# Rows of a group dealt out by partition, four neighbouring rows to each, in a graph attention and GRU kernel

### What does this kernel compute?

```python
def layer0(h, adj, weight, att_weight):          # 4 heads of 32
    wh = (h @ weight).reshape(n, 4, 32)
    logit_parent, logit_child = wh . att_weight[:, :32], wh . att_weight[:, 32:]
    e = leaky_relu(logit_parent[:, None] + logit_child[None], 0.2)
    att = softmax(where(adj > 0, e, -9e15), axis=1)
    return (att applied to wh).reshape(n, 128)

def layer1(states, adj, W_msg, b_msg, W_ih, W_hh, b_ih, b_hh):
    msg = relu((adj @ states) @ W_msg.T + b_msg)
    return gru_cell(msg, states, W_ih, W_hh, b_ih, b_hh)

h = relu(layernorm(x));  x = x + layer0(h, adj, ...)
h = relu(layernorm(x));  x = x + layer1(h, adj, ...)
```

### Which lines change?

A group still has the same 512 rows. Before, its tile t held rows 128t to 128t+127, a row a partition; now partition p holds rows 4p to 4p+3, and tile t takes row 4p+t of each. The loads of x, the stores of both tables and of the output, one a group or more as before, so find four rows (2 KB, or 2112 B in the first table) side by side in memory for each partition, and the buffers they leave from are laid out without gaps. The loads of adj still have 16 KB a row, with the rows of one load 128 KB apart in place of 32 KB. Constants that turn a place in a tile into a row number follow. The branch for dense inputs follows as well and is left out below.

```diff
@@ -73,10 +73,13 @@
         wh_table = nc.dram_tensor("wh_table", [N, TW], F32, kind="Internal").ap()
         g_table = nc.dram_tensor("g_table", [N, D], F32, kind="Internal").ap()
         adj_values = adj.rearrange("i (j o) -> (i j) o", o=1)
-        x_rows = x.rearrange("(t p) d -> p t d", p=P)
-        out_rows = out.rearrange("(t p) d -> p t d", p=P)
-        wh_rows = wh_table.rearrange("(t p) d -> p t d", p=P)
-        g_rows = g_table.rearrange("(t p) d -> p t d", p=P)
+
+        def by_group(a):
+            return a.rearrange("(q p t) d -> p q t d", p=P, t=G)
+
+        x_rows, out_rows, adj_rows = by_group(x), by_group(out), by_group(adj)
+        wh_rows = by_group(wh_table)
+        g_rows = by_group(g_table)
 
 
         x1 = sb("x1", [P, T, D])
...
         epsc = sb("epsc", [P, 1])
-        g_buf = t_buf
+        g_buf = t_buf[:].rearrange("p a g c -> p a (g c)")[:, :, 0:G * D].rearrange("p a (g d) -> p a g d", g=G)
 
         st0 = sb("st0", [P, T, 6])
...
         edges_first = ind[:, IND, :].bitcast(F32).rearrange("p (b k d) -> p b k d", b=4, k=G)
-        t_bufs = [rows_in[:, n % 2, :, n // 2, :] for n in range(TBUFS)]
+        rows_flat = rows_in[:].rearrange("p a g k c -> p (a g k c)")
+        t_bufs = [rows_flat[:, n * G * TW:(n + 1) * G * TW].rearrange("p (g c) -> p g c", g=G) for n in range(TBUFS)]
 
...
                 def load(tile, half, slot):
                     a, b = CUT[half], CUT[half + 1]
-                    sp.dma_start(adj_in[:, slot, 0:b - a], adj[bass.ds(tile * P, P), a:b]).then_inc(adj_sem[slot], 16)
+                    sp.dma_start(adj_in[:, slot, 0:b - a], adj_rows[:, tile // G, tile % G, a:b]).then_inc(adj_sem[slot], 16)
 
                 for c in range(0, T // XC, 2):
-                    sp.dma_start(x1[:, c * XC:(c + 1) * XC, :], x_rows[:, c * XC:(c + 1) * XC, :]).then_inc(x_in[c], 16)
+                    sp.dma_start(x1[:, c * XC:(c + 1) * XC, :].rearrange("p (q t) d -> p q t d", t=G), x_rows[:, c * XC // G:(c + 1) * XC // G]).then_inc(x_in[c], 16)
                 for n in range(SLOTS):
                     load(n // 2, n % 2, n)
                 for n in range(SLOTS, 2 * T):
@@ -474,7 +482,7 @@
                 with sp.If(general < 1):
                     for q in range(NG):
                         sp.wait_ge(fin_done, q + 1)
-                        sp.dma_start(out_rows[:, q * G:(q + 1) * G, :], fin[:, q % 2]).then_inc(out_done[q % 2], 16)
+                        sp.dma_start(out_rows[:, q], fin[:, q % 2]).then_inc(out_done[q % 2], 16)
...
                     pool.wait_ge(table_rows, q + 1)
-                    pool.dma_start(wh_rows[:, tiles(q * G), :], t_bufs[q % TBUFS]).then_inc(table_out[q % TBUFS], 16)
+                    pool.dma_start(wh_rows[:, q], t_bufs[q % TBUFS]).then_inc(table_out[q % TBUFS], 16)
                 for n in range(TBUFS):
                     pool.wait_ge(table_out[n], 16 * ((NG - 1 - n) // TBUFS + 1))
                 rows(0)
...
                 for c in range(1, T // XC, 2):
-                    act.dma_start(x1[:, c * XC:(c + 1) * XC, :], x_rows[:, c * XC:(c + 1) * XC, :]).then_inc(x_in[c], 16)
+                    act.dma_start(x1[:, c * XC:(c + 1) * XC, :].rearrange("p (q t) d -> p q t d", t=G), x_rows[:, c * XC // G:(c + 1) * XC // G]).then_inc(x_in[c], 16)
 
                 def deviation0(c):
                     act.wait_ge(var_done, c + 1)
...
-                    nc.scalar.copy(g_buf[:, par, :, 0:D], ps_tr).then_inc(g_copied, 1)
+                    nc.scalar.copy(g_buf[:, par], ps_tr).then_inc(g_copied, 1)
                     act.wait_ge(g_copied, s + 1)
-                    act.dma_start(g_rows[:, tiles(s * G), :], g_buf[:, par, :, 0:D]).then_inc(g_out[par], 16)
+                    act.dma_start(g_rows[:, s], g_buf[:, par]).then_inc(g_out[par], 16)
 
...
                 link(V.tensor_copy(idx_r[32:33, :], scratch[32:33, :]))
                 for t in range(G):
-                    V.tensor_scalar(iota1[:, t * P:(t + 1) * P], iota[:], float(t * P + 1), None, ALU.add)
+                    V.tensor_scalar(iota1[:, t * P:(t + 1) * P], iota[:], float(G), float(t + 1), ALU.mult, ALU.add)
                 V.memset(ones_f[:], 1.0)
...
-                V.tensor_scalar(wrap[:], iota1[:, 0:P], pid_low[:, 0:1], 2.0, ALU.subtract, ALU.is_equal)
+                V.tensor_scalar(wrap[:], iota[:], pid_low[:, 0:1], 1.0, ALU.subtract, ALU.is_equal)
...
                 for t in range(G):
                     V.tensor_copy(send[:, t, K - 1:K], pid1[:])
-                    ins = V.tensor_scalar(send2[:, t, C2 - 1:C2], pid1[:], float(t * P), None, ALU.add)
+                    ins = V.tensor_scalar(send2[:, t, C2 - 1:C2], pid[:], float(G), float(t + 1), ALU.mult, ALU.add)
                 ins.then_inc(const_done, 1)
 
                 def bias_sums():
...
 
                 def edge_columns(s, par):
                     for t in range(G):
-                        ins = V.tensor_scalar(ownT[:, par, t, :], iota1[:, 0:P], recv[:, t, K - 1:K], None, ALU.is_equal)
+                        ins = V.tensor_scalar(ownT[:, par, t, :], iota[:], recv[:, t, K - 1:K], -1.0, ALU.subtract, ALU.is_equal)
                     link(ins)
 
```

More of the change, by code:

```diff
@@ L249, in gat_gru_kernel @@
         all_rows = ind[:].rearrange("p b c -> p (b c)").bitcast(F32).rearrange("p (t d) -> p t d", t=T)
+        all_tiles = all_rows.rearrange("p (q t) d -> p q t d", t=G)
         gen_max = gen[:, 0:4 * P].rearrange("p (h i) -> p h i", h=H)
@@ L427, in tile_of, with rows_at @@
             return a[:, bass.ds(t, 1), :].rearrange("p o d -> p (o d)")
+        def rows_at(a, q, t):
+            return a[:, bass.ds(q, 1), t, :].rearrange("p o d -> p (o d)")
         def units(m):
@@ L486, in _ @@
                     sp.wait_ge(gen_clear, 1)
[L487 to L491, removed]
-                    sp.wait_ge(gen_tile, T + 1)
[L493 to L498, removed]
+                    for t in range(G):
+                        sp.dma_start(all_tiles[:, :, t, :], wh_rows[:, :, t, 0:D]).then_inc(gen_all, 16)
+                    with sp.Fori(0, NG) as q:
+                        for t in range(G):
+                            sp.wait_ge(gen_tile, q * G + (t + 1))
+                            sp.dma_start(adj_row, rows_at(adj_rows, q, t)).then_inc(gen_in, 16)
+                            sp.dma_start(gen_x, rows_at(x_rows, q, t)).then_inc(gen_in, 16)
+                    sp.wait_ge(gen_tile, T + 1)
+                    for t in range(G):
+                        sp.dma_start(all_tiles[:, :, t, :], g_rows[:, :, t, :]).then_inc(gen_all, 16)
+                    with sp.Fori(0, NG) as q:
+                        for t in range(G):
+                            sp.wait_ge(gen_tile, q * G + (T + t + 1))
+                            sp.dma_start(adj_row, rows_at(adj_rows, q, t)).then_inc(gen_in, 16)
+                            sp.wait_ge(gen_final, q * G + (t + 1))
+                            sp.dma_start(rows_at(out_rows, q, t), gen_out).then_inc(gen_stored, 16)
                     sp.wait_ge(gen_stored, 16 * T)
@@ L806, in _ @@
                 with act.Else():
[L807 to L823, removed]
@@ new lines, in _ @@
+                    with act.Fori(0, NG) as q:
+                        for t in range(G):
+                            with act.Fori(0, T) as b:
+                                act.wait_ge(gen_lg_done, q * (G * T) + b + (t * T + 1))
+                                nc.scalar.activation(gen_ex, gen_lg, ACT.Exp).then_inc(gen_ex_done, 1)
+                            act.wait_ge(gen_var, q * G + (t + 1))
+                            nc.scalar.activation(sd[:, 0:1], mv[:, 0, 1:2], ACT.Sqrt, bias=epsc[:, 0:1]).then_inc(gen_sd, 1)
+                            act.wait_ge(gen_ln, q * G + (t + 1))
+                            nc.scalar.activation(gen_h, tile_of(x1, q * G + t), ACT.Relu, bias=nmr1[:, tiles(q * G + t, 1)], scale=rs1[:, tiles(q * G + t, 1)]) \
+                                .then_inc(gen_h_done, 1)
+                            act.wait_ge(gen_tr, q * G + (t + 1))
+                            nc.scalar.copy(gen_rows[:, 0, :], ps[:, 6, 0:P]).then_inc(gen_rows_done, 1)
+                            act.wait_ge(gen_g_mm, q * G + (t + 1))
+                            nc.scalar.copy(gen_msg, ps[:, 6, 0:P]).then_inc(gen_g_done, 1)
+                            act.wait_ge(gen_g_done, q * G + (t + 1))
+                            act.dma_start(rows_at(g_rows, q, t), gen_msg).then_inc(gen_g_out, 16)
+                            act.wait_ge(gen_g_out, q * (16 * G) + (16 * t + 16))
+                            act.sem_inc(gen_tile, 1)
@@ L1136, in _ @@
                     pe.wait_ge(gen_bias_done, 1)
-                    pe.wait_ge(gen_all, 16)
+                    pe.wait_ge(gen_all, 16 * G)
                     with pe.Fori(0, T) as i:
@@ L1162, in _ @@
```

(45 more changed lines are left out.)

### What did one profiled run look like?

The page is one execution under the profiler, slowest core; times in us unless marked ns, Lnnn a source line. Parts: engine busy times, 40 slices in busy tenths (PEclk is TensorE's granted clock), DMA queues, the critical chain, the costliest instruction groups (busy, mean ns, idle before and its releaser), DMA issues.

```text
span 970.3 us, 12632 instructions
## 1 busy us (share of the span) xinstructions
PE 738.2 (76%) x3549; PEld 481.9 (50%) x3597; DVE 728.8 (75%) x3060; ACT 657.1 (68%) x662; POOL 520.1 (54%) x517
## 2 busy tenths in 40 slices
PE   0485875788787977978696887777774686899997
PEld 0154542456563654646364454545452674466654
DVE  6567584878888788888878786968787774587774
ACT  0497593878878788878697878777785152355542
POOL 4011117463736447372644667575757477777770
PEclk9898776987978789797978878888877666999998
DMA  9989999899999999999999999999982012233231
GB/s 306 407 345 419 416 401 412 350 383 420 413 421 413 419 416 417 422 410 404 411 387 418 389 419 403 419 398 409 387 360 51 17 29 52 62 82 83 72 81 50
DMA packets 55719, 304.93 MB, mean 314 GB/s; under 512 B 13793, under 2 KB 31411, under 8 KB 39264
## 3 DMA queue, kind: packets, MB, share of 16 engines
q1 hardware_dynamic: 27936, 274.74, 69.3%
q0 software_dynamic: 17120, 22.56, 8.0%
q10 hardware_dynamic: 10592, 6.82, 2.3%
HBM read 295.65 MB, written 12.71 MB: 318 GB/s over the span
## 4 chain that ended last, share of the span: by engine, by line
DMA 36%; PE 29%; DVE 18%; ACT 10%; issue 5%; POOL 1%; ACTq 0%; POOLq 0%; DVEq 0%
DMA adj_in<-in_adj 30%; ACT ind L633 9%; PE ps L886 5%; DMA x<-in_x 4%; PE ps L1087 3%; DVE cand L1324 2%; PE ps L978 2%; PE ps L976 2%; PE ps L1089 2%; PE ps L1109 1%; PE ps L1110 1%; PE ps L1098 1%; PE ps L1101 1%; PE ps L1104 1%; PE ps L1111 1%
## 5 line engine op out<-in xcount | busy, mean ns | idle before, releaser
L633 ACT ACTIVATE ind<-adj_in 128x4096 bf16<-128x4096 int32 x128 | 462.4, 3613 | 77.1 <-DMA adj_in<-in_adj 66.2
L886 PE MATMUL ps<-ind,bit_w 128*128 128x512 bf16 x1018 | 301.5, 442 | 57.9 <-ACT ind L633 51.9
L531 POOL DMA_INDIRECT val<-in_adj,val_idx x144 | 146.5, 1017 | 193.8 <-DVE val_idx L1520 153.9
L522 POOL DMA_INDIRECT rows_in<-wh_table,idx x192 | 207.0, 1078 | 79.0 <-issue 66.5
L886 PEld LDWEIGHTS ps<-ind,bit_w 128*128 128x128 bf16 x1024 | 111.1, 111 | 211.4 <-issue 68.0
L584 POOL DMA_INDIRECT adj_in<-g_table,idx x96 | 98.1, 1022 | 30.1 <-issue 29.3
L1324 DVE MAX8 cand<-ps 128x8 f32<-128x256 f32 x256 | 90.5, 414 | 16.9 <-PE ps L886 16.6
L554 POOL DMA_DIRECT2D wh_table<-rows_in x16 | 12.2, 761 | 109.0 <-DVE rows_in L1278 109.0
L976 PE MATMUL ps<-dsend,after_off 128*128 128x21 f32 x256 | 43.0, 319 | 19.0 <-DVE mv L1452 19.0
L976 PEld LDWEIGHTS ps<-dsend,after_off 128*128 128x128 f32 x256 | 42.5, 258 | 25.5 <-issue 25.3
L931 PE MATMUL ps<-rows_in,ident 128*128 128x132 f32 x128 | 32.5, 343 | 19.7 <-DVE rows_in L1429 19.6
(11 more groups left out here) (275 smaller groups left out, 1535.4 us busy)
## 6 DMA issues: line engine op xcount, KB each, us to landing
adj_in<-in_adj SPq DMA_DIRECT2D x128, 2048.0 KB, 17.3
wh_table<-rows_in POOLq DMA_DIRECT2D x16, 264.0 KB, 8.7
g_table<-t_buf ACTq DMA_DIRECT2D x16, 256.0 KB, 25.5
out<-rows_in SPq DMA_DIRECT2D x16, 256.0 KB, 2.3
rows_in<-wh_table,idx POOLq DMA_INDIRECT x192, 6.5
val<-in_adj,val_idx POOLq DMA_INDIRECT x144
adj_in<-g_table,idx POOLq DMA_INDIRECT x112, 2.6
ind<-g_table,idx POOLq DMA_INDIRECT x16, 6.6
```

The lines of the kernel that those rows point to most:

```text
L522: nc.gpsimd.indirect_dma_start(out=rows_in[:, s % 2, t, k, :], out_offset=None, in_=wh_table, in_offset=bass.IndirectOffsetOnAxis(ap=idx[: ...
L531: nc.gpsimd.indirect_dma_start(out=val2[:, s, k:k + 1], out_offset=None, in_=adj_values, in_offset=bass.IndirectOffsetOnAxis(ap=val_idx2[: ...
L633: nc.scalar.activation(ind[:, (tile * 2 + half) % IND, :], adj_in[:, slot, 0:b - a].bitcast(I32), ACT.Relu, bias=1.0, scale=-1.0, accum_ou ...
L886: ins = nc.tensor.matmul(o, bit_w[:, b, :], ind[:, (tile * 2 + half) % IND, c0:c0 + HALF], start=False, stop=(b == BITS - 1))
```

### How long did it take before?

| what | value |
|---|---|
| time, median of 3 | 973.62 us (971.18 to 974.99) |
| profiled execution | 972.08 us, its span 970.3 us |
| busy, share of span | PE 76%, DVE 75%, ACT 68%, POOL 54% |
| mean granted TensorE clock | 0.836 |
| DMA packets | 55719, of 304.93 MB; 13793 of them under 512 B |

### What happened to the run time?

The edit hardly moved the run time (+0.38%).

The changed kernel takes 976.89 us (median of 42, 973.17 to 981.83) beside 974.24 us for the one before (median of 42, 964.63 to 979.20): ratio 1.0038, 95% interval 1.0023 to 1.0052. It is slower, by 2.7 us. Its profiled execution took 977.85 us, with a span of 976.0 us.

The account below looks back on a forecast made before the run. For its first 735 us, streaming adj, the kernel was taken as bound by TensorE and VectorE early, by transfers later; the tail not by transfers. 973.6 - 7 (packets) - 4 (earlier x) = 962.6, predicted as 963 us, range 950 to 974.

Parts of the forecast that it names:

- The step that failed: At the start: x, on the chain for 37.94 us, should land 10 us or more earlier; counted as 4 us gained.
- The term for packets, -7 us: Under the adj stream: 2 KB packets for x, first table and 13/16 of message table save 10 us, counted as 7.
- Its strongest way to the other side: In the adj stream: 128 KB row spacing lowers memory's rate by 3%, giving 985 us; slower had chance 0.11 overall.
- the rest is neutral: On every engine: the same computation, apart from a second operation on a 128x128 VectorE comparison; no time counted.
- Output stores and row gathers: The 512 B output stores and row gathers were claimed to be worth nothing.

### Why was the prediction wrong?

The prediction was 963 us, range 950 to 974, with a chance of 0.72 for faster by over 0.5%; measured were 976.89 beside 974.24 us (ratio 1.0038, 1.0023 to 1.0052).

**The main cause is the order of the transfers at the start.** The loads of x ahead of adj on SyncE's queue became cheaper to issue (1.02 us instead of 2.92) and to drain, so adj's 16 KB packets started 5.2 us earlier (7.2 instead of 12.4 us after the first packet). ScalarE's queue still held 421 of its 1024 weight packets and all of its x; served about one for one with packets of 0.62 us, W_hh, the last of the weights, landed 27.8 us after its issue instead of 6.7, and VectorE could take up the second quarter of x, the next in the queue, at 35.5 us instead of 21.1. ScalarE converts no adj before it has the square roots of that quarter, so its first conversion came at 39.8 us instead of 25.4. Nothing emptied adj's slots meanwhile, and the stream stood nearly still from 35 to 45 us (68 GB/s instead of 418). Holding the first adj load back until the weights had landed, one wait, took the changed kernel from 976.9 to 963.2 us (median of 4); holding it for x as well gave 964.95 us; and reading only SyncE's part of x in 512 B pieces again, more DMA work, gave 964.8 us, because it too let adj start late (15.1 us after the first packet).

**The step that failed** was "with a quarter of the packets it should land 10 us or more earlier ... I count 4". It had x in turns with adj, rightly, but took the moment when adj begins for fixed. That moment is set by the very transfers that the change made cheaper. The last quarter of x did come earlier (its statistics start at 47.8 us only because VectorE was late; it was no longer waited for), but the first need is for the weights and the second quarter. By the four medians the term is +8.1 us and not -4: the hold for weights and x gives the changed kernel 11.9 us (976.89 to 964.95) and the kernel before 3.9 us (974.24 to 970.36). With the -5.4 us that lie between the two held kernels that makes the measured +2.7, by the way the terms are taken. The 3.9 us are not clear of zero (ratio 0.9968, 0.9933 to 1.0003), so the +8.1 is uncertain by 3 us or more either way, an estimate from that interval. That an earlier x is worth something was no error: in the changed kernel with the hold the first conversion of adj started when it did in the kernel before (25.3 and 25.4 us), but VectorE waited 0.4 us for x in place of 15.9, 9.2 of them for the last quarter, and the 33rd piece of adj was taken up at 210.2 instead of 218.3 us.

**The term for packets, -7 us, had about the right size for partly wrong reasons.** With the hold in both kernels the change is worth 5.4 us by the medians (970.36 to 964.95), 4.3 by the means. The list of packets has 4 x 27.2 ns becoming 84.9 ns for the 2048 stores of the message table, 49 us of engine time, of which 13/16 fall under the stream: 2.5 us of span; and x's 2048 packets taking 24 and 16 ns less each, another 2.6 us (2.9 by the two held kernels); together 5.1. The forecast let the first table take part (4.3 MB), but its queue has 17120 packets and 8.0% in both kernels: nothing that shows was saved. And it took x for packets of 512 B; they were 2 KB before, gathered from four places, and only slower. That 7 came near 5 is in part luck. The packets under one queue's line were read as one kind, and the number of them that would go away was not checked against the 10592 of the row: 8192 of those were the message table alone.

**Its strongest way to the other side**, adj rows 128 KB apart lowering the memory's rate, did not happen: 412 GB/s with the old pitch and 413 with the new, and 977.4 us with the old pitch put back. That the kernel became slower came about by another way, which the prediction did not name.

**That the rest is neutral held.** VectorE is busy 729.3 us in the changed kernel and 728.8 in the one before, TensorE 733.4 and 738.2, and the mean granted TensorE clock was 0.843 and 0.836, so the clock does not explain the loss, and the second operation in the comparisons costs nothing that shows. Output stores and row gathers brought nothing. From the last adj piece to the end the changed kernel took 237.1 us and the one before 235.7; with the hold, 237.0 and 238.4, so no cost of the change lies there. The delay of the start was not made up later: it went through the early, compute-paced part (the 33rd piece of adj was taken up at 223.3 instead of 218.3 us) and, the DMA engines being full after it, was still 4.3 us at the last piece (738.95 instead of 734.61 us).

The Trainium skill, "DMA: Bandwidth & Descriptors", section "Queues, rings and completion order", says that each DMA engine takes the queues with work in turn, a packet of several descriptors at a time. The changed kernel's trace agrees with turns: 235 pieces of 16 KB and 251 small ones started in the same 10 us. So the small queue got half of the pieces and a small share of the bytes; how many pieces an engine takes at one turn these counts do not show.

Open stays how much of the loss the late weights alone would have made. In the changed kernel's trace the second quarter of x ended last (35.5 us, W_hh by 30.2), and it stood behind the weights in the same queue; no run delayed one without the other. Open is also why the kernel before scatters more (964.63 to 979.20 us, 11 of 42 executions under 971) than the changed one (973.17 to 981.83): each has one trace, so whether its start came out differently from one execution to the next is not shown.

### What carries over to other kernels?

A transfer that becomes cheaper lets the next one on its queue start earlier, here by 5.2 us: ask what that one will be served in turns with. Where a long stream of large packets shares the DMA engines with the few small loads that the first work needs, start the stream when those have landed; here one wait at the start was worth 13.7 us on the changed kernel, though the stream was issued 10 us later. It is no gain by itself: on the kernel before, where most of these loads were through in time, the hold gave 3.9 us, not clear of zero. To see what the few loads hold up, read from the program what the engine that empties the stream's buffers does first. And before a row of a queue is used to price a change, count which transfers make up its packets: a number that does not fit the story (10592, where ScalarE's half of x and the message table in 512 B pieces would alone be 4096 + 8192 = 12288) is the warning.

### What did the runs show of the hardware?

- Bytes that lie side by side on the receiving side were moved in 2 KB packets even when gathered from four places of 512 B: 116 and 102 ns a packet in the mean, against 92 and 87 ns from one place; with adj held back in both kernels 115 and 125 against 98 and 96 ns.
- A packet of 512 B in a store took 27.2 ns of a DMA engine and one of 2 KB 84.9 ns, 18.8 and 24.1 GB/s; a 16 KB read took 0.61 us in the median and 0.63 in the mean.
- Eight loads of 256 KB issued in a row on ScalarE's queue, in pieces of 512 B and with SyncE's queue at work beside it, held ScalarE for 25.9 us; two of 1 MB in the changed kernel took 2.23 us.
- Two queues, one with 16 KB pieces and one with 512 B or 2 KB pieces, started 235 and 251 of them in the same 10 us.
- Rows of 16 KB read at a pitch of 32 or of 128 KB gave the same 412 to 413 GB/s.
